# GpSimd adds up the values of the last 16 result tiles of the second encoder matrix

### What is the reference?

```python
def _ln(x, g, b):
    m = x.mean(-1, keepdims=True)
    v = ((x - m) ** 2).mean(-1, keepdims=True)
    return (x - m) / jnp.sqrt(v + 1e-05) * g + b
def enc(W1, b1, g, be, W2, b2):
    h = jax.nn.gelu(_ln(x @ W1.T + b1, g, be), approximate=False)
    return (h @ W2.T + b2).reshape(Bsz, N, D)
sr = enc(er_W1, er_b1, er_g1, er_be1, er_W2, er_b2)
si = enc(ei_W1, ei_b1, ei_g1, ei_be1, ei_W2, ei_b2)
```

### What does the change do?

For C12 and C11 of m = 1 the addition of the tile into `stats` is issued by GpSimd, placed in GpSimd's program after the load of the same step. It waits until VectorE has summed the block before in the same half of `stats`, and the GpSimd additions wait for each other. VectorE keeps the addition of the squares. A new semaphore `pool_summed` counts the additions; the engines that overwrite `c_buf` (ScalarE after M4, VectorE after M2) and TensorE, before it forms the means, wait for it.

```diff
+        def on_pool(m, name):
+            return m == 1 and name in (C12, C11)
+
+        def pool_count(name, t):
+            return (0 if name == C12 else KH) + t + 1
...
+            def add_values(m, name, t):
+                half = cols(1 if name == C11 else 2)
+                pool.wait_ge(bank_free, final_count(m, name, t))
+                pool.wait_ge(summed, stat_count(m, C22 if name == C12 else C21))
+                if pool_count(name, t) > 1:
+                    pool.wait_ge(pool_summed, pool_count(name, t) - 1)
+                nc.gpsimd.tensor_tensor(stats[:, m, 0, half], stats[:, m, 0, half], c_buf[:, c_of(name), t, :],
+                                        ALU.add).then_inc(pool_summed, 1)
...
                 if h_at(s + SLOTS):
                     load_h(*h_at(s + SLOTS))
+                for tile in stats_at(s):
+                    if on_pool(*tile[:2]):
+                        add_values(*tile)
...
                     if 0 < m < 3:
                         act.wait_ge(summed, stat_count(m - 1, C11))
+                    if m == 2:
+                        act.wait_ge(pool_summed, 2 * KH)
...
                     dve.wait_ge(stored[0], 64 * m)
+                    if m == 2:
+                        dve.wait_ge(pool_summed, KH)
...
-                if q % TILES >= 1:
-                    dve.wait_ge(summed, 2 * q - 1)
-                dve.tensor_tensor(stats[:, m, 0, half], stats[:, m, 0, half], c_buf[:, c_of(name), t, :],
-                                  ALU.add).then_inc(summed, 1)
+                if not on_pool(m, name):
+                    if q % TILES >= 1:
+                        dve.wait_ge(summed, 2 * q - 1)
+                    dve.tensor_tensor(stats[:, m, 0, half], stats[:, m, 0, half], c_buf[:, c_of(name), t, :],
+                                      ALU.add).then_inc(summed, 1)
                 dve.wait_ge(squared, q + 1)
                 if q % TILES >= 1:
                     dve.wait_ge(summed, 2 * q)
                 dve.tensor_tensor(stats[:, m, 1, half], stats[:, m, 1, half], square[:, q % 2, :],
-                                  ALU.add).then_inc(summed, 1)
+                                  ALU.add).then_inc(summed, 2 if on_pool(m, name) else 1)
...
                 pe.wait_ge(summed, 64 * (e + 1))
+                if e == 1:
+                    pe.wait_ge(pool_summed, 2 * KH)
```

More of the change, by code:

```diff
@@ L134, in encoders @@
         squared = m_.sem("squared")
+        pool_summed = m_.sem("pool_summed")
         summed = m_.sem("summed")
```

### What does the profiler show before the change?

One profiled execution on the slowest core, in us unless ns is written; L12 is line 12 of the kernel. 1 busy time (PEld: TensorE's weight loads), 2 busy tenths in 40 slices (PEclk: granted clock), 3 DMA queues, 4 the chain that ended last, 5 costly groups with the idle time before them and its releaser, 6 DMA issues. The chain is left out here.

```text
span 2754.5 us, 36211 instructions
## 1 busy us (share of the span) xinstructions
PE 2652.2 (96%) x13648; PEld 2174.3 (79%) x13648; DVE 1958.9 (71%) x2539; ACT 1186.7 (43%) x1620; POOL 242.6 (9%) x363
## 2 busy tenths in 40 slices
PE   8999999998999999997999999998999999999887
PEld 6887888886788888886888888887777888888675
DVE  6688978889998888885654545554332798999653
ACT  4453355334552355323534433433433455445363
POOL 3160001001000111011000000000000111110000
PEclk9999999999999999999999999999999999999999
DMA  9667656376546766764311121122786334434210
GB/s 362 223 210 259 245 177 237 130 279 214 199 149 242 281 227 236 266 240 131 111 39 30 53 61 61 61 76 75 218 225 197 117 122 138 133 119 137 96 65 31
DMA packets 193942, 445.84 MB, mean 162 GB/s; under 512 B 18834, under 2 KB 82338, under 8 KB 193572
## 3 DMA queue, kind: packets, MB, share of 16 engines
q1 hardware_dynamic: 157860, 321.53, 35.4%
q0 software_dynamic: 35968, 122.79, 13.1%
HBM read 345.16 MB, written 99.09 MB: 161 GB/s over the span
## 5 line engine op out<-in xcount | busy, mean ns | idle before, releaser
L637 PE MATMUL enc_acc<-enc_x_hi,enc_w_hi 128*128 128x512 f32 x1792 | 703.1, 392 | 29.0 <-DVE enc_x_lo L505 16.1
L638 PE MATMUL enc_acc<-enc_x_lo,enc_w_hi 128*128 128x512 f32 x1792 | 699.8, 390 | 0.0
L639 PE MATMUL enc_acc<-enc_x_hi,enc_w_lo 128*128 128x512 f32 x1792 | 699.7, 390 | 0.0
L637 PEld LDWEIGHTS enc_acc<-enc_x_hi,enc_w_hi 128*128 128x128 f32 x1792 | 337.9, 189 | 108.5 <-DVE enc_w_lo L498 17.3
L639 PEld LDWEIGHTS enc_acc<-enc_x_hi,enc_w_lo 128*128 128x128 f32 x1792 | 337.9, 189 | 70.3
L638 PEld LDWEIGHTS enc_acc<-enc_x_lo,enc_w_hi 128*128 128x128 f32 x1792 | 338.2, 189 | 69.9 <-issue 0.5
L389 ACT ACTIVATE enc_w_hi<-keep_carry 128x1024 fp32r<-128x1024 f32 x149 | 157.6, 1058 | 343.0 <-DVE keep_carry L481 254.1
L498 DVE TENSOR_TENSOR enc_w_lo<-keep_carry,enc_w_hi 128x1024 fp32r<-128x1024 f32 x149 | 181.9, 1221 | 85.6 <-ACT enc_w_hi L389 85.3
L1042 PE MATMUL att_ps<-att_s_hi,att_w_hi 128*128 128x512 f32 x512 | 202.9, 396 | 14.5 <-DVE att_s_lo L914 12.1
L1043 PE MATMUL att_ps<-att_s_lo,att_w_hi 128*128 128x512 f32 x512 | 199.9, 391 | 0.0
L1044 PE MATMUL att_ps<-att_s_hi,att_w_lo 128*128 128x512 f32 x512 | 199.8, 390 | 0.0
(11 more groups left out here) (247 smaller groups left out, 4798.8 us busy)
## 6 DMA issues: line engine op xcount, KB each, us to landing
keep_carry<-w_enc SPq DMA_DIRECT2D x256, 512.0 KB, 4.5
enc_w_more<-w_enc SPq DMA_DIRECT2D x128, 512.0 KB, 4.5
pre<-enc_c_buf POOLq DMA_DIRECT2D x32, 1024.0 KB, 5.7
enc_raw<-pre POOLq DMA_DIRECT2D x64, 256.0 KB, 6.5
mixed<-att_out_st SPq DMA_DIRECT2D x32, 512.0 KB, 3.1
attn<-out_out_st SPq DMA_DIRECT2D x16, 1024.0 KB, 4.9
keep_carry<-attn SPq DMA_DIRECT2D x32, 512.0 KB, 4.1
int_top<-top_x POOLq DMA_DIRECT2D x31, 512.0 KB, 4.8
```

Of the source, the lines that this page charges most:

```text
L637: pe.matmul(acc[:, t, :], w_hi[:, s % RING, rows], x_hi[:, s % RING, :], start=k == 0, stop=False)
L638: pe.matmul(acc[:, t, :], w_hi[:, s % RING, rows], x_lo[:, s % RING, :], start=False, stop=False)
L639: last = pe.matmul(acc[:, t, :], w_lo[:, s % RING, rows], x_hi[:, s % RING, :], start=False, stop=k == KH - 1)
```

### How fast was the old version?

| what | us |
|---|---|
| median of three runs | 2752.82 |
| profiled execution, its own time | 2756.35 |
| its span in the profile | 2754.5 |
| TensorE (PE) busy in the span | 2652.2 |
| VectorE (DVE) busy | 1958.9 |
| ScalarE (ACT) busy | 1186.7 |
| GpSimd (POOL) busy | 242.6 |
| TensorE idle before the first matmul of a group of three (L637), whole run | 29.0 |

### Did it help?

Run time stayed within half a per cent, up by 0.31%.

The changed kernel takes 2761.92 us (median of seven runs, 2758.68 to 2766.67); the kernel before 2754.05 us (median of seven runs, 2751.5 to 2754.97). The ratio is 1.0031 with a 95% interval of 1.002 to 1.0042: it is slower, by 8.5 us with an interval of 5.5 to 11.6 us.

The account below looks back on a forecast made before the run. TensorE bounds the kernel almost everywhere, but VectorE paces the changed stretch. Relief of 3.5, 1.2 and 1.2 us brings the takeover 5.9 us sooner; slow matmuls add at most 2 to 3 us. Forecast 2746.5 us, range 2742 to 2751.5.

Parts of the forecast that it names:

- VectorE paces the stretch: Between 664 and 702 us TensorE idles 9.8 us, all waiting for VectorE: 4.5 us within M2, 5.3 us for the takeover.
- Two additions fewer: In M2's C12 steps, VectorE's 7.78 us loop turns about 1.17 us sooner; 5.9 us with the C11 additions before the takeover.
- A gap of some 4 us: TensorE ends M2 about 5 us earlier too, leaving this gap before M4; slow matmuls after it give at most 2 to 3 us.
- GpSimd has time: At 1.43 us each, GpSimd's 16 additions take 23 us, done well before the takeovers and the means need them.
- Strongest way to the other side: GpSimd additions slow VectorE through SBUF or delay loads; at 1.43 us each, about 2766 us; slower by over 0.2%: chance 0.05.
- The other six additions: Taking these from VectorE in M4 gains nothing, since TensorE runs there without a wait.

### Why was the prediction wrong?

The main cause of the outcome: while GpSimd adds, VectorE's instructions with two inputs in SBUF are held up, by 1.1 us for each of the 16 additions, 17.6 us in all, and the change put the additions into a stretch where VectorE sets the pace and does almost nothing but such instructions: the steps of M2, the first of the seven half-size products of the third matrix, up to the point where VectorE takes M2's eight result banks over from PSUM (the takeover). Three experiments show it. The 16 GpSimd additions alone, with VectorE's work unchanged, made the kernel 10.5 us slower (6.6 to 14.3); with memsets in their place, which read nothing and stand behind the same waits, VectorE's instructions kept their 0.69 and 1.22 us and M2 its length; and the takeovers, which read PSUM, were not lengthened by GpSimd additions beside them (5.35 us for eight, as before).

The Trainium skill states this, in "SBUF — State Buffer", section "Who interferes with whom": a VectorE instruction with two SBUF inputs contends with a GpSimd instruction that reads SBUF, not with one that only writes it. The traces agree in both halves: an instruction of 0.69 us took 1.65 us and more beside the additions of the changed kernel, and 0.68 us beside the memsets.

Point by point:

- *VectorE paces the stretch.* Right, and it is why the delay counts in full: the takeover of M2 came 9.3 us later and the kernel took 8.5 us more (5.5 to 11.6).
- *Two additions fewer make each M2 step that sums tiles of the block C12 1.17 us shorter, 5.9 us in all up to the takeover.* Right in mechanism, a little too large. With the additions left out and nothing put on GpSimd, a step was 0.97 us shorter and the takeover 5.1 us earlier. The kernel as a whole gained 2.5 us there (0 to 5.2), less than was forecast for the end.
- *A gap of some 4 us remains ahead of the next product (M4), and the slow matmuls behind it mostly stay.* Right for the gap, 4.1 us with the additions left out. Of the slow matmuls more than half stayed: behind the gap 14 start 0.39 us or more apart in the kernel before, and 8 in that run. TensorE's granted clock was 0.50 (1.2 of 2.4 GHz) from 692 to 698 us before, and 0.72 in the mean of the 6 us from 688 to 694 us with the additions left out.
- *GpSimd has time: 1.43 us for such an operation, read from its additions in the head.* This is the step that failed. The 1.43 us was a fair price for GpSimd (1.47 us measured), but the price for VectorE was put at nothing. The rows in the head could not show it. Beside the additions that start there at 2657.57 us VectorE does this before the change, and a reciprocal after it:

```profile
2657.52 0.69 DVE L2214 TENSOR_TENSOR head_stat<-head_stat 128x512 f32<-128x512 f32 x1
2658.24 0.69 DVE L2216 TENSOR_TENSOR head_stat<-head_ps,head_stat 128x512 f32<-128x512 f32 x1
2658.97 0.67 DVE L2218 TENSOR_SCALAR head_stat<-head_stat 128x512 f32<-128x512 f32 x1
```

  The second row has one input in PSUM (head_ps), the third has one tile as input. The first is the only one with both inputs in SBUF; it had started 0.05 us ahead of GpSimd and took its 0.69 us.
- *Strongest way to the other side: the additions hold VectorE for 1.43 us each, 23 us less 9.6 us, about 2766 us.* This was the mechanism that came true, with a smaller size: 17.6 us for 16, not 23 us. At the takeover the sum closes: the relief alone gave 5.1 us and the change lost 9.3 us, so the additions cost 14.4 us there. That is 17.6 us less the 3.2 us of waiting for ScalarE that VectorE no longer had, since ScalarE was ready by the time VectorE came. With 0.05 for a slower kernel it was given too small a chance.
- *The other six additions, which VectorE makes in M4, buy nothing, since TensorE runs without a wait there.* Fitting: with eight GpSimd additions run at the takeover and into M4, VectorE lost 3.3 us there and the kernel's time did not move (ratio 1.0002). But GpSimd ran ahead: in the changed kernel it had done all 16 additions by 676.2 us, within M2, so these six bought nothing and were paid for in M2 as well, at 1.1 us each an estimated 6.6 us.

The loads that GpSimd issues later were not the cause: with memsets in place of the additions VectorE took from the third step of M2 to the takeover as long as before, 49.84 us, and in the changed kernel VectorE waited for no load from 640 to 705 us.

### What carries over to other kernels?

Before work is moved from VectorE to GpSimd, look at what VectorE does meanwhile: beside the GpSimd additions of the changed kernel VectorE's instructions with two inputs in SBUF became 0.9 to 1.7 us longer, while those that read PSUM, or ran beside a memset, did not. GpSimd's own idle time and the duration of its operation say nothing of that price; a row in which the same operation ran beside VectorE is evidence only if VectorE then ran instructions with the same kinds of operands. The same additions can be free where TensorE does not wait for VectorE, and dear where VectorE sets the pace; an engine whose waits let it run ahead may do them in the wrong place.

### What did the runs show of the hardware?

An addition on GpSimd that reads one tile as both inputs and writes another was cheaper for both engines than one that reads two tiles and writes back into the first (which of the two differences counts was not separated): 1.23 us instead of 1.47 us on GpSimd, 0.88 us instead of 1.1 us of delay for VectorE. In both cases VectorE lost less than the GpSimd row lasts. The Trainium skill, in "SBUF — State Buffer", section "SBUF: two separate sides", calls the sharing an exclusive lock that is held for the whole instruction; by these rows the hold-up was 0.7 to 0.75 of the row. The rows of GpSimd are rough, and may hold time in which GpSimd itself waited, so this does not decide it.
